# Maxima scores on two 64-row halves and two banks, with five banks in turn for units and tasks

## The chip, the cores and the metric

The kernel runs on one core of a Trainium2 chip. The metric is the device time of one execution in microseconds. Before the change it is 483.56 us, the median of 3 runs (483.06 to 484.73). Five engines work side by side on the core and are tied together by semaphores: TensorE (PE, with its weight loads shown as PEld), VectorE (DVE), ScalarE (ACT), GpSimd (POOL) and SyncE (SP), which issues nearly all DMAs. Each engine runs its own instructions in order.

## The reference

A gated block: cross attention and then a mixture of experts, both added to x behind a tanh gate. Cut to what matters:

```python
x = x + tanh(g_xattn[0]) * xattn(layernorm(x), ctx, ctx, mask, ...)   # 8 batches, 256 queries, 512 keys, E = 128
#   q = Q @ Wq.T + bq ; k = K @ Wk.T + bk ; v = V @ Wv.T + bv         # 16 heads of 8
#   scores = q k / sqrt(8), masked with -inf ; attn = softmax(scores) ; attn v ; @ Wo.T + bo
x = x + tanh(g_ffn[0]) * ffn(layernorm(x), ...)                       # 16 experts, top 4 of the router's softmax
#   hmid = gelu(x @ w1[e] + b1[e]) ; out += (hmid @ w2[e] + b2[e]) * combine[:, e]
```

## The kernel before

The work has two stages. The attention stage goes over 8 batches; the expert stage goes over 16 experts in two halves of the tokens and is not touched by the change.

**Heads and their layout.** The 16 heads of a batch go in G = 4 groups of HG = 4. The keys of a group lie in one of five buffers `k_pad[s]`, of 128 rows and four slabs of 512 keys. Slab `i` holds head `i` of the group in rows 32i to 32i + 31 and zeros in all others. The queries of the four heads are stacked in `q_stack`, 32 rows for each head. Products are made from fp32r parts, a high and a low half, which is why a head of 8 values takes up to 32 rows.

**Two kinds of score products.** The softmax needs the maximum of each row (a query and a head), and then the exponentials in transposed form (keys on partitions), since the product with the values wants them so.

- `scores(s)`, here called maxima scores, computes four heads of 128 queries against 512 keys: four matmuls of 32 rows each (row tiles of 32, which run side by side), into the four banks `sc` of PSUM (0 to 3). `row_max(s)` on VectorE reduces these four banks, 128 x 2048, to four maxima a query. There are B x BLOCKS = 64 of them. `scores(s)` waits by `max_done` until `row_max(s - 1)` has read the banks. They run LEAD = 5 blocks ahead.
- `minus_max(m)` (every four blocks) writes the negated maxima into `neg_m`, `transpose_max(m)` on TensorE turns them, and `shift(m)` on VectorE adds them to the queries as further rows: `q_shift`. So the second product comes out with the maximum already taken off.
- `scores_t(u)`, a unit, is one head against 2 x 128 keys: two matmuls of 128 rows (only 32 of which are not zero) and 256 columns into one bank. ScalarE's `exp(u)` takes it to `probs`. There are 256 units, four to a block.
- `values(n, kt)` multiplies `probs` with `v_one`: four matmuls of 32 output columns side by side, into bank 7.

**Blocks.** TensorE's program in `attention` (L1194 to L1241) is a loop over 64 blocks k, eight to a batch. Each block issues: two units, the transpose of maxima where one is due (blocks 3 and 7 of a batch), the maxima scores of block k + 5, two units, two `values`, and then one or two tasks that `passing(b, kk)` (L162) hands out. Tasks for ScalarE are xn_t, k, q, attn_t, x1_t and v; tasks for VectorE are heads_t0 and heads_t1 (finished by `normalise`), wo (`residual`), logits (`logits_out`) and max_t (`shift`). ScalarE's loop (L688 to L700) takes four exps, then the heads copy of each second block, then the task's copy. VectorE's loop (L960 to L992) takes the shift where one is due, `row_max`, `minus_max` after blocks 2 and 6, then the task, statistics of x1 in blocks 5 and 6 and, in batch 6, parts of the router.

**Banks.** Units and tasks share three banks `st` (4, 5, 6) in turn, in the order of the list `ORDER` (L178): `next_bank` waits until the user three places back has been read.

```python
scores_t(HG * k, masked)                      # L1217
scores_t(HG * k + 1, masked)
if name == "max_t":
    transpose_max(at, next_bank(name, at))
if k + LEAD < B * BLOCKS:
    scores(k + LEAD, masked)
scores_t(HG * k + 2, masked)
scores_t(HG * k + 3, masked)
```

All mask entries of these inputs are kept, so the branch with `masked=False` is the one that runs. The printed functions follow.

Of the kernel before, what the change touches and what calls it, by code (L numbers as in the profile page):

```python
# [31 lines left out]
BLOCKS = UNITS // HG  # L32
LEAD = 5
HALVES = 2 * B
# [31 lines left out]
def build(nc, t):  # L66

    ctx = ExitStack()
    with ctx:
# [86 lines left out]
        sc = banks[:, 0:4, :]  # L156
        st = [banks[:, n, :] for n in (4, 5, 6)]
# [21 lines left out]
        for k in range(B * BLOCKS):  # L179
            for_act, for_dve = passing(k // BLOCKS, k % BLOCKS)  # L180
            is_max = for_dve is not None and for_dve[0] == "max_t"
            ORDER += [("unit", HG * k), ("unit", HG * k + 1), for_dve if is_max else None, ("unit", HG * k + 2),
                      ("unit", HG * k + 3), for_act, None if is_max else for_dve]
# [3 lines left out]
        def bank_of(task, b):  # L187
# [4 lines left out]
            if (task, b) in place:  # L192
                return st[place[task, b] % 3]
# [253 lines left out]
        def _(pool):  # L447
            def bias_q(b):

                pool.wait_ge(ld_maskq[b % 2], 16 * (b // 2 + 1))  # L450
                if b >= 2:
                    pool.wait_ge(max_done, (b - 1) * BLOCKS)
# [12 lines left out]
            def x_plus_bo(b):  # L465
# [7 lines left out]
                pool.wait_ge(max_done, (b + 1) * BLOCKS)  # L473
# [118 lines left out]
        def _(act):  # L592
# [34 lines left out]
            def exp(u):  # L627
# [5 lines left out]
                kt, i = 2 * (j // 4), j % 4  # L633
# [54 lines left out]
            for k in range(B * BLOCKS):  # L688
                b, kk = k // BLOCKS, k % BLOCKS
                for j in range(HG):  # L690
                    exp(HG * k + j)
                if k and k % 2 == 0:
                    heads_copy(k // 2 - 1)
                task = passing(b, kk)[0]
                if task:
                    if task == ("v", 1):
                        act.wait_ge(v_zero[1], 2)
                    copies[task[0]](task[1])
                if b == B - 2 and kk == 1:
                    router_exp(0)  # L700
# [33 lines left out]
        def _(dve):  # L734
# [80 lines left out]
            def row_max(s):  # L815

                b, g, qt = s // BLOCKS, s % BLOCKS // 2, s % 2
                if s % BLOCKS == 0 and b >= 2:
                    dve.wait_ge(xbo_ok, b - 1)
                dve.wait_ge(sc_full, s + 1)  # L820
                dve.tensor_reduce(maxes[:, b % 2, qt, g, :], sc, AX_X, ALU.max).then_inc(max_done, 1)  # L821

            def minus_max(m):

                dve.wait_ge(max_done, 4 * (m + 1))
# [128 lines left out]
            for n in range(LEAD - 1):  # L954
                row_max(n)
            minus_max(0)
            shift(0)
            row_max(LEAD - 1)
            gated_bo()
            for k in range(B * BLOCKS):  # L960
# [5 lines left out]
                if n < B * BLOCKS:  # L966
                    row_max(n)
# [10 lines left out]
                if task == "logits":  # L978
                    logits_out(at)
# [11 lines left out]
                if b == B - 1 and kk == 6:  # L991
                    weights_out(0, [banks[:, 2, :], banks[:, 3, :]])  # L992
# [59 lines left out]
        def _(pe):  # L1052
# [323 lines left out]
```

## Time and profile before

| | us |
|---|---|
| median of 3 runs (lowest, highest) | 483.56 (483.06, 484.73) |
| profiled execution, its own time | 480.52 |
| its span, first to last instruction | 478.7 |
| PE busy | 428.6 (90%) |
| DVE busy | 374.7 (78%) |
| ACT busy | 319.0 (67%) |
| POOL busy | 143.8 (30%) |
| maxima reductions (`row_max`), 64 | 146.4 |
| exps of units, 256 | 138.1 |
| matmuls of units, 512 | 102.0 |
| matmuls of values, 1024 | 70.3 |
| matmuls of maxima scores, 256 | 35.0 |

How to read it: the four engines overlap, so the shares don't add up to one. Matmuls that run side by side are counted once in a busy time; their mean durations overlap. In a timeline the distance from one start to the next tells what a piece costs on an engine, which is less than the two durations suggest, since the end of one matmul overlaps the next. The attention stage lies between about 21 and 278 us of the span.

### The profile page before, as it was taken

Reading aid. Unit: us, or ns where it says so; the run is one execution under the profiler, and the core shown is the slowest. Engines: PE = TensorE matmul, PEld = TensorE weight load, DVE = VectorE, ACT = ScalarE, POOL = GpSimd, SP = SyncE. Lnnn points to the kernel's source line nnn. Section 1 sums busy time; section 2 is a strip of 40 time slices with the busy share of each in tenths; the row PEclk is TensorE's granted clock in tenths of the full one; section 3 lists DMA queues with packets and bytes.
Section 4 is the critical chain, followed back from the end, with each engine's and each line's share of the span. In section 5 each row is a group of like instructions: output and inputs, shape, how many; then the busy total and the mean of one; then the engine's idle time right before and its main releaser. Section 6 shows DMA issues by size and latency. Waiting matters only on the chain.

```text
span 478.7 us, 8158 instructions
## 1 busy us (share of the span) xinstructions
PE 428.6 (90%) x2908; PEld 299.4 (63%) x2908; DVE 374.7 (78%) x483; ACT 319.0 (67%) x483; POOL 143.8 (30%) x255
## 2 busy tenths in 40 slices
PE   4248899999999999999988999979999999999993
PEld 2024465656656556566555667756788888888882
DVE  5568866877878778788988149999788888888885
ACT  2313757767677676777747765876677777777771
POOL 6331244347547475457157440100000000000000
PEclk9999989999999999999989999999999999999998
DMA  8555644533464725656072075205265642323102
GB/s 270 175 148 163 171 120 134 146 105 106 129 201 146 227 79 165 181 155 209 24 221 110 2 233 214 88 1 176 74 195 192 201 137 88 93 110 103 48 0 90
DMA packets 42745, 64.96 MB, mean 136 GB/s; under 512 B 9696, under 2 KB 21360, under 8 KB 42512
## 3 DMA queue, kind: packets, MB, share of 16 engines
q1 hardware_dynamic: 41440, 63.75, 42.6%
q10 hardware_dynamic: 1264, 0.67, 0.5%
q8 instruction: 25, 0.41, 0.3%
q14 instruction: 16, 0.13, 0.1%
HBM read 47.49 MB, written 17.69 MB: 136 GB/s over the span
## 4 chain that ended last, share of the span: by engine, by line
PE 67%; DVE 20%; issue 4%; DMA 3%; ACT 3%; POOL 1%; SPq 1%; DVEq 0%; ACTq 0%; POOLq 0%
PE banks L1281 16%; PE banks L1173 11%; PE banks L1187 10%; DVE maxes L821 10%; PE banks L1157 6%; PE banks L1270 5%; PE banks L1268 5%; PE banks L1269 5%; DVE probs L1000 2%; DVE k_pad L1004 2%; PE banks L1081 2%; PE banks L1085 2%; DMA k_rows<-k_lo 1%; PE banks L1126 1%; DMA q_stack<-q_rows 1%
## 5 line engine op out<-in xcount | busy, mean ns | idle before, releaser
L821 DVE TENSOR_REDUCE maxes<-banks 128x4 f32<-128x2048 f32 x64 | 146.4, 2288 | 38.0 <-PE banks L1157 37.9
L634 ACT ACTIVATE probs<-banks 128x512 f32<-128x512 f32 x256 | 138.1, 601 | 44.5 <-PE banks L1173 42.9
L1173 PE MATMUL banks<-q_shift,k_pad 128*128 128x256 f32 x512 | 102.0, 319 | 4.6 <-ACT q_all L612 3.3
L1173 PEld LDWEIGHTS banks<-q_shift,k_pad 128*128 128x128 f32 x512 | 73.3, 197 | 28.5 <-issue 10.3
L1000 DVE TENSOR_TENSOR probs<-probs,v_one 128x1024 f32<-128x1024 f32 x64 | 78.3, 1225 | 13.5 <-ACT probs L706 12.4
L712 ACT ACTIVATE k_pad<-probs 128x1024 fp32r<-128x1024 f32 x64 | 68.0, 1062 | 29.3 <-PE banks L1281 18.2
L1004 DVE TENSOR_TENSOR k_pad<-probs,k_pad 128x1024 fp32r<-128x1024 f32 x64 | 78.9, 1233 | 7.3 <-ACT k_pad L712 1.8
L706 ACT ACTIVATE probs<-banks,b 128x1024 f32<-128x1024 f32 x64 | 71.3, 1116 | 17.2 <-PE banks L1270 17.2
L1187 PE MATMUL banks<-probs,v_one 128*32 128x256 f32 x1024 | 70.3, 393 | 0.0
L1281 PE MATMUL banks<-k_pad 128*128 128x512 f32 x192 | 49.6, 395 | 4.3 <-DVE k_pad L1004 4.3
L1281 PE MATMUL banks<-k_pad,w_hi 128*128 128x512 f32 x128 | 45.6, 397 | 0.1
L1157 PE MATMUL banks<-k_pad,q_stack 32*128 32x512 f32 x256 | 35.0, 535 | 11.7 <-DVE maxes L821 6.8
L1281 PEld LDWEIGHTS banks<-k_pad 128*128 128x128 f32 x192 | 35.7, 188 | 13.8 <-DVE k_pad L1004 5.6
L1187 PEld LDWEIGHTS banks<-probs,v_one 128*32 128x32 f32 x1024 | 27.1, 110 | 20.5 <-issue 1.3
L1281 PEld LDWEIGHTS banks<-k_pad,w_hi 128*128 128x128 f32 x128 | 24.1, 188 | 6.6 <-DVE k_pad L1004 1.0
L1157 PEld LDWEIGHTS banks<-k_pad,q_stack 32*128 32x128 f32 x256 | 13.4, 196 | 22.7 <-DVE maxes L821 7.6
L1268 PE MATMUL banks<-h_lo,w_hi 128*128 128x512 f32 x64 | 25.6, 400 | 0.0
L1270 PE MATMUL banks<-h_hi,k_pad 128*128 128x512 f32 x64 | 25.4, 397 | 0.0
L1268 PE MATMUL banks<-h_lo,k_pad 128*128 128x512 f32 x64 | 25.4, 397 | 0.0
L1281 PE MATMUL banks<-k_pad,w_lo 128*128 128x512 f32 x64 | 25.3, 396 | 0.0
L1269 PE MATMUL banks<-h_hi,k_pad 128*128 128x512 f32 x64 | 25.3, 395 | 0.0
L1270 PE MATMUL banks<-h_hi,w_hi 128*128 128x512 f32 x64 | 25.3, 395 | 0.0
(141 smaller groups left out, 505.0 us busy)
## 6 DMA issues: line engine op xcount, KB each, us to landing
v_one<-expert_weights SPq DMA_DIRECT2D x32, 512.0 KB, 3.7
k_pad<-k_rows SPq DMA_DIRECT2D x128, 64.0 KB, 2.4
k_rows<-k_hi SPq DMA_DIRECT2D x16, 256.0 KB, 3.0
q_stack<-q_rows SPq DMA_DIRECT2D x32, 128.0 KB
w_raw<-in_experts SPq DMA_DIRECT2D x16, 256.0 KB, 4.2
k_pad<-w_kept SPq DMA_DIRECT2D x16, 256.0 KB, 5.0
w_kept<-w_hi SPq DMA_DIRECT2D x12, 256.0 KB, 3.7
w_kept<-w_lo SPq DMA_DIRECT2D x12, 256.0 KB, 4.3
```

What stands on the lines that cost most here:

```text
L634: act.activation(probs[:, kt:kt + 2, i, :], bank_of("unit", u).rearrange("p (k q) -> p k q", k=2), ACT.Exp, scale=SCALE).then_inc(exp_done, 1)
L706: act.activation(gel[v % 2], hid[v % 2].rearrange("p a c -> p (a c)"), ACT.Gelu, bias=b1[:, e, mt:mt + 1]).then_inc(gelu_ok, 1)
L712: act.activation(g_hi[:, v % 2, :], gw[v % 2], ACT.Copy).then_inc(g_hi_ok, 1)
L821: dve.tensor_reduce(maxes[:, b % 2, qt, g, :], sc, AX_X, ALU.max).then_inc(max_done, 1)
L1000: dve.tensor_tensor(gw[v % 2], gel[v % 2], cw[v // MT % CWBUFS], ALU.mult).then_inc(gw_ok, 1)
L1004: dve.tensor_tensor(g_lo[:, v % 2, :], gw[v % 2], g_hi[:, v % 2, :].bitcast(F32), ALU.subtract).then_inc(g_lo_ok, 1)
L1157: last = pe.matmul(sc[:, i, :], q_stack[tile, b % 2, g, qt * P:(qt + 1) * P], k_pad[s // 2 % KBUFS][tile, i, :], start=not masked, stop=True)
L1173: last = pe.matmul(bank[:, s * NQ:(s + 1) * NQ], k_pad[u // 8 % KBUFS][:, i, (kt + s) * P:(kt + s + 1) * P], q_shift[:, u // 16 % 2, g % 2 ...
L1187: last = pe.matmul(ov[R * i:R * (i + 1), :], v_one[:, b % 2, kt, HG * i + g, :], probs[:, kt, i, :], start=kt == 0, stop=kt == KT - 1)
L1268: pe.matmul(hid[v % 2][:, c, :], high[:, w], h_lo[:, h], start=True, stop=False)
L1270: last = pe.matmul(hid[v % 2][:, c, :], high[:, w], h_hi[:, h], start=False, stop=True)
L1281: last = pe.matmul(out, wt[:, w], gt[:, v % 2, g], start=False, stop=True, skip_group_check=True)
```

## The change

The change does this:

- `scores` becomes a product of half a block: two matmuls of 64 rows each, for heads `s % 2` and `s % 2 + 2` of the group, into the two banks `sc` (now 0 and 1). There are 128 of them. Each still waits for the reduction just before it. `row_max` reduces two banks, 128 x 1024, into every second column of the maxima.
- `scores_t` handles two units at once. They use the upper and the lower 64 rows (heads in the order SIDE = 0, 2, 1, 3), each with a bank of its own, with their matmuls alternating.
- `st` has five banks (2 to 6), and a bank waits for the user five places back.
- A block's order on TensorE becomes: two units, maxima scores of the first pair, transpose of maxima, tasks, two units, maxima scores of the second pair, values. On ScalarE: two exps, the task's copy, two exps, the heads copy. On VectorE: shift, first reduction, the part of the task that reads PSUM, second reduction, `minus_max`, statistics.
- The counts of `max_done` are doubled wherever they are waited for.

The diff, cut to its core (the order list, `exp`'s index, the counts of two GpSimd waits and the banks of the transposed router weights follow the same pattern):

```diff
-        sc = banks[:, 0:4, :]
-        st = [banks[:, n, :] for n in (4, 5, 6)]
+        sc = banks[:, 0:2, :]
+        st = [banks[:, n, :] for n in (2, 3, 4, 5, 6)]
...
-                for j in range(HG):
-                    exp(HG * k + j)
-                if k and k % 2 == 0:
-                    heads_copy(k // 2 - 1)
+                exp(HG * k)
+                exp(HG * k + 1)
                 task = passing(b, kk)[0]
...
+                exp(HG * k + 2)
+                exp(HG * k + 3)
+                if k and k % 2 == 0:
+                    heads_copy(k // 2 - 1)
...
                 dve.wait_ge(sc_full, s + 1)
-                dve.tensor_reduce(maxes[:, b % 2, qt, g, :], sc, AX_X, ALU.max).then_inc(max_done, 1)
+                dve.tensor_reduce(maxes[:, b % 2, qt, g, s % 2::2], sc, AX_X, ALU.max).then_inc(max_done, 1)
...
                 if n < B * BLOCKS:
-                    row_max(n)
-                    if n % 4 == 3:
-                        minus_max(n // 4)
+                    row_max(2 * n)
                 if task.startswith("heads_t"):
                     normalise(at, int(task[-1]))
                 if task == "wo":
                     residual(at)
+                if task == "logits":
+                    logits_out(at)
+                if n < B * BLOCKS:
+                    row_max(2 * n + 1)
+                    if n % 4 == 3:
+                        minus_max(n // 4)
+                if task == "wo":
                     x1_statistics(at, 0)
...
                 n = place[task, b]
-                if n >= 3:
-                    pe.wait_ge(*taken(*ORDER[n - 3]))
-                return st[n % 3]
+                if n >= len(st):
+                    pe.wait_ge(*taken(*ORDER[n - len(st)]))
+                return st[n % len(st)]
...
                 wait(pe, max_done, s)
...
-                for i in range(HG):
-                    tile = slice(R * i, R * (i + 1))
-                    last = pe.matmul(sc[:, i, :], q_stack[tile, b % 2, g, qt * P:(qt + 1) * P], k_pad[s // 2 % KBUFS][tile, i, :],
+                for half in range(2):
+                    i, tile = 2 * half + s % 2, slice(2 * R * half, 2 * R * (half + 1))
+                    last = pe.matmul(sc[:, half, :], q_stack[tile, b % 2, g, qt * P:(qt + 1) * P], k_pad[n % KBUFS][tile, i, :],
                                      start=not masked, stop=True)
                 last.then_inc(sc_full, 1)
...
-                bank = next_bank("unit", u)
+                pair = [(SIDE[u % HG], next_bank("unit", u)), (SIDE[u % HG + 1], next_bank("unit", u + 1))]
...
                 for s in range(2):
-                    last = pe.matmul(bank[:, s * NQ:(s + 1) * NQ],
-                                     k_pad[u // 8 % KBUFS][:, i, (kt + s) * P:(kt + s + 1) * P],
-                                     q_shift[:, u // 16 % 2, g % 2, :], start=not masked, stop=not masked or s == 1)
-                last.then_inc(st_full, 1)
+                    for i, bank in pair:
+                        tile = slice(2 * R * (i // 2), 2 * R * (i // 2 + 1))
+                        last = pe.matmul(bank[:, s * NQ:(s + 1) * NQ],
+                                         k_pad[u // 8 % KBUFS][tile, i, (kt + s) * P:(kt + s + 1) * P],
+                                         q_shift[tile, u // 16 % 2, g % 2, :], start=not masked, stop=not masked or s == 1)
+                        if s:
+                            last.then_inc(st_full, 1)
...
                     scores_t(HG * k, masked)
-                    scores_t(HG * k + 1, masked)
+                    if k + LEAD < B * BLOCKS:
+                        scores(2 * (k + LEAD), masked)
                     if name == "max_t":
                         transpose_max(at, next_bank(name, at))
-                    if k + LEAD < B * BLOCKS:
-                        scores(k + LEAD, masked)
-                    scores_t(HG * k + 2, masked)
-                    scores_t(HG * k + 3, masked)
-                    if k % 2:
-                        values(k // 2, 0)
-                        values(k // 2, 1)
...
+                    scores_t(HG * k + 2, masked)
+                    if k + LEAD < B * BLOCKS:
+                        scores(2 * (k + LEAD) + 1, masked)
+                    if k % 2:
+                        values(k // 2, 0)
+                        values(k // 2, 1)
```

## Rows read from the trace of the kernel before

**Rows 1.** Stages: length, busy time (instructions) of PE, PEld, DVE, ACT, POOL; granted clock; DMA.
```profile
20.90:71.50 50.60, 40.06 (x260) 23.22 (x260) 38.51 (x59) 21.43 (x42) 13.23 (x16) 0.97 0.55 150
71.50:190.30 118.80, 112.50 (x1050) 72.23 (x1048) 91.20 (x103) 85.07 (x171) 65.08 (x126) 1.00 0.49 144
190.30:220.10 29.80, 28.38 (x266) 18.28 (x264) 22.82 (x26) 21.38 (x44) 15.93 (x32) 1.00 0.53 159
220.10:251.10 31.00, 28.03 (x260) 17.95 (x258) 28.16 (x50) 20.14 (x42) 14.74 (x30) 0.94 0.50 157
```

**Rows 2.** Timeline, TensorE, one block with tasks: start, us, engine, line, what, count.
```profile
188.83 1.16 PE L1085 MATMUL banks<-wqkvo,ctx_t 128*128 128x128 f32 x8
...
192.80 0.72 PE L1173 MATMUL banks<-q_shift,k_pad 128*128 128x256 f32 x4
193.45 0.50 PE L1157 MATMUL banks<-k_pad,q_stack 32*128 32x512 f32 x4
193.88 0.74 PE L1173 MATMUL banks<-q_shift,k_pad 128*128 128x256 f32 x4
194.55 1.07 PE L1187 MATMUL banks<-probs,v_one 128*32 128x256 f32 x16
195.55 1.13 PE L1081 MATMUL banks<-ctx_t,wqkvo 128*128 128x512 f32 x2
196.51 0.60 PE L1092 MATMUL banks<-ident,out_g 128*128 128x128 f32 x4
196.87 1.09 PE L1173 MATMUL banks<-q_shift,k_pad 128*128 128x256 f32 x4
```

**Rows 3.** Timeline, all engines: a round from reduction to scores to reduction.
```profile
203.35 2.28 DVE L821 TENSOR_REDUCE maxes<-banks 128x4 f32<-128x2048 f32 x1
...
205.68 0.19 PEld L1157 LDWEIGHTS banks<-k_pad,q_stack 32*128 32x128 f32 x4 [0.24 <-DVE maxes L821]
...
206.24 2.29 DVE L821 TENSOR_REDUCE maxes<-banks 128x4 f32<-128x2048 f32 x1 [0.61 <-PE banks L1157]
```

**Rows 4.** Groups of VectorE: line, what, shapes, count, busy, mean ns, idle before.
```profile
L840 DVE TENSOR_TENSOR q_shift<-banks,q_stack 128x512 fp32r<-128x512 f32 x8 | 5.5, 691 | 5.8 <-PE banks L1126 5.8
...
L1000 DVE TENSOR_TENSOR probs<-probs,v_one 128x1024 f32<-128x1024 f32 x18 | 21.9, 1222 | 3.1 <-ACT probs L706 2.0
```

**Rows 5.** Timelines of VectorE and TensorE around the shift of a block 7.
```profile
212.39 0.49 DVE L768 BATCH_NORM_STATS2 stats<-x 128x6 f32<-128x128 f32 x2
...
213.27 2.28 DVE L821 TENSOR_REDUCE maxes<-banks 128x4 f32<-128x2048 f32 x1
...
215.81 0.19 DVE L833 TENSOR_TENSOR neg_m<-maxes,neg_m 128x16 fp32r<-128x16 f32 x1
...
216.15 0.44 PE L1126 MATMUL banks<-ident_r,neg_m 128*128 128x128 f32 x2 [0.62 <-DVE logits L864]
...
216.62 0.69 DVE L840 TENSOR_TENSOR q_shift<-banks,q_stack 128x512 fp32r<-128x512 f32 x1 [0.46 <-PE banks L1126]
```

**Rows 6.** Timelines of TensorE and VectorE, start of the stage and batch 0.
```profile
24.33 0.80 PE L1157 MATMUL banks<-k_pad,q_stack 32*128 32x512 f32 x4 [0.47 <-DVE maxes L821]
...
25.18 2.29 DVE L821 TENSOR_REDUCE maxes<-banks 128x4 f32<-128x2048 f32 x1 [0.91 <-PE banks L1157]
...
45.20 2.41 DVE L741 BATCH_NORM_STATS2 stats<-x_sb 128x6 f32<-128x128 f32 x12
...
57.23 0.17 DVE L759 SCALAR_TENSOR_TENSOR rstd<-rstd 128x12 f32<-128x12 f32 x1
```

**Rows 7.** Timeline of TensorE, long waits, and one stage of 1 us.
```profile
245.63 0.48 PE L1126 MATMUL banks<-ident_r,neg_m 128*128 128x128 f32 x2 [1.91 <-DVE logits L864]
...
247.93 1.72 PE L1187 MATMUL banks<-probs,v_one 128*32 128x256 f32 x16
...
248.00:249.00 1.00, 1.00 (x12) 0.53 (x16) 1.00 (x1) 0.69 (x2) 0.76 (x4) 0.50 0.79 299
...
261.96 0.44 PE L1126 MATMUL banks<-ident_r,neg_m 128*128 128x128 f32 x2 [1.42 <-DVE attn L849]
```

More of the change, by code:

```diff
@@ L451, in bias_q @@
                 if b >= 2:
-                    pool.wait_ge(max_done, (b - 1) * BLOCKS)
+                    pool.wait_ge(max_done, (b - 1) * PAIRS)
                     pool.wait_ge(maskq_ok, b - 1)
@@ L953, in _ @@
             dve.wait_ge(minus_ok, 3)
-            for n in range(LEAD - 1):
-                row_max(n)
+            for s in range(2 * (LEAD - 1)):
+                row_max(s)
             minus_max(0)
             shift(0)
-            row_max(LEAD - 1)
+            row_max(2 * LEAD - 2)
+            row_max(2 * LEAD - 1)
             gated_bo()
@@ L991, in _ @@
                 if b == B - 1 and kk == 6:
-                    weights_out(0, [banks[:, 2, :], banks[:, 3, :]])
+                    weights_out(0, [banks[:, 0, :], banks[:, 1, :]])
             def weigh(v):
@@ L1149, in scores @@
                         pe.wait_ge(ld_q0[g], 16)
-                    pe.wait_ge(ld_k[s // 2 % KBUFS], 64 * (s // 2 // KBUFS + 1))
+                    pe.wait_ge(ld_k[n % KBUFS], 64 * (n // KBUFS + 1))
                 wait(pe, max_done, s)
                 if masked:
-                    for i in range(HG):
-                        pe.matmul(sc[:, i, :], ident_b[:, :], maskq[:, b % 2, qt, :], start=True, stop=False)
-                for i in range(HG):
-                    tile = slice(R * i, R * (i + 1))
-                    last = pe.matmul(sc[:, i, :], q_stack[tile, b % 2, g, qt * P:(qt + 1) * P], k_pad[s // 2 % KBUFS][tile, i, :],
+                    for half in range(2):
+                        pe.matmul(sc[:, half, :], ident_b[:, :], maskq[:, b % 2, qt, :], start=True, stop=False)
+                for half in range(2):
+                    i, tile = 2 * half + s % 2, slice(2 * R * half, 2 * R * (half + 1))
+                    last = pe.matmul(sc[:, half, :], q_stack[tile, b % 2, g, qt * P:(qt + 1) * P], k_pad[n % KBUFS][tile, i, :],
                                      start=not masked, stop=True)
@@ L1167, in scores_t @@
                         pe.wait_ge(maskt_ok, b + 1)
[L1168 removed]
+                pair = [(SIDE[u % HG], next_bank("unit", u)), (SIDE[u % HG + 1], next_bank("unit", u + 1))]
                 if masked:
[L1170 to L1171 removed]
+                    for _, bank in pair:
+                        pe.matmul(bank, ident_b[:, :], maskt[:, b % 2, kt:kt + 2, :].rearrange("p k q -> p (k q)"),
+                                  start=True, stop=False)
                 for s in range(2):
[L1173 to L1176 removed]
+                    for i, bank in pair:
[5 more added lines that the diff above has]
+                            last.then_inc(st_full, 1)
             def values(n, kt):
@@ L1207, in attention @@
                 for n in range(LEAD - 1):
-                    scores(n, masked)
+                    scores(2 * n, masked)
+                    scores(2 * n + 1, masked)
                     second_batch(n)
@@ L1212, in attention @@
                 transpose_max(0, next_bank("max_t", 0))
-                scores(LEAD - 1, masked)
+                scores(2 * LEAD - 2, masked)
+                scores(2 * LEAD - 1, masked)
                 for k in range(B * BLOCKS):
@@ L1238, in attention @@
                         tasks[name](at, next_bank(name, at))
+                    scores_t(HG * k + 2, masked)
[4 more added lines that the diff above has]
+                        values(k // 2, 1)
+                    elif k:
+                        values(k // 2 - 1, 2)
+                        values(k // 2 - 1, 3)
                     if k == B * BLOCKS - 3:
-                        pe.wait_ge(max_done, B * BLOCKS)
-                        transpose_weights(0, [banks[:, 2, :], banks[:, 3, :]])
+                        pe.wait_ge(max_done, B * PAIRS)
+                        transpose_weights(0, [banks[:, 0, :], banks[:, 1, :]])
             pe.wait_ge(ld_w, 16)
```

33 lines of the change are left out of this document (14 added, 19 removed).

## The prediction

> **What bounds the kernel now.** The sum is made against the profiled execution (span 478.7 us, 480.5 us with what lies around it; the median of three runs is 483.6 us, 0.6% more). I first read the table of stages, to see which engine has no slack: from 71.5 to 190.3 us, four batches of eight blocks in 118.8 us or 29.7 us a batch, TensorE is busy 112.5 us, VectorE 91.2 and ScalarE 85.1 [rows 1]. So in the attention stage TensorE bounds: 28.1 us of work a batch and 1.6 us of waits, while VectorE has some 7 us idle.
>
> Next comes the timeline of TensorE for one block, where the distance from start to start is what a piece costs [rows 2]: first two units 0.65 us, maxima scores 0.43, last two units 0.67, values 1.00, together 2.75; then tasks (k 0.96, a heads transpose 0.36). Four matmuls of a pair of units with 0.12 us each would be 0.47; the other 0.2 us stands wherever the tile shape changes (units to scores, scores to units, units to values).
>
> Last I read the loop that this engine hides [rows 3]: the reduction ends at 205.63, TensorE's next weight load for scores starts at 205.68, and the next reduction at 206.24. That is 0.05 + 0.56 + 2.28 = 2.89 us a round. There is one round in a block of 3.7 us, so the loop has 0.8 us of slack; here TensorE was just held by it for 0.24 us.
>
> **The change part by part.** *Units in pairs on halves.* A pair becomes two rounds of two matmuls side by side, 0.24 us instead of 0.47. The maxima scores become two rounds of 512 columns; a round streams in some 0.21 us (0.43 less a shape change of 0.2), with no shape change next to units. Per block: 2 x 0.24 + 2 x 0.21 + values 1.0 + three changes of shape (into the tasks, out of them, into values) 0.6 = 2.5 us against 2.75. A batch is 8 x 2.75 = 22.0 us of these pieces now and 20.0 then; the other 28.1 - 22.0 = 6.1 us are tasks and stay. TensorE's work falls from 28.1 to 26.1 us a batch. Nothing in the trace shows two 64-row matmuls side by side; the nearest is the four of 32 rows that share 0.51 us [rows 2], so I take full overlap, and no overlap at the other end.
>
> *Five banks for units and tasks.* A reused bank is five users back, not three, which can take away most of the 1.6 us of waits, such as 0.62 us ahead of the transpose of maxima, whose bank still held the logits [rows 5]. At best a batch is 26 us: 3.7 us x 7.5 batches = 28 us saved, if nothing else binds. I take these waits as gone; the loop below is longer than they are.
>
> *Two banks behind the maxima scores.* This is the part that decides. Four banks filled and reduced at once become two banks filled and reduced twice; the wait for `max_done` is still on the reduction just before, so nothing of a round overlaps with the next. A reduction of 1024 columns: 2048 take 2.29 us, 512 of the shift 0.69 and 1024 of a multiply 1.22 [rows 3, 4], a straight line with 0.155 us fixed, so 1.22 us. The filling costs 0.56 from weight load to reduction whatever the number of tiles (its parts stream side by side). A round is 0.05 + 0.56 + 1.22 = 1.83 us, and a block has two: 3.66 us, where before it was 2.89.
>
> Against it stands TensorE's own work between rounds. From the second scores to the next first: 0.21 + 0.2 + 1.0 + 0.24 = 1.65, below 1.83. From first to second: 0.21 + 0.2 + tasks + 0.2 + 0.24 = 0.85 + tasks; that beats 1.83 in block 1 (k and heads, 1.32: 2.15 us) and in block 7 (the v projection, 1.16 us busy at 188.83 [rows 2], and the transpose of maxima: up to 2.3), where the shift takes longer still, see below. So the loop sets the pace: 16 x 1.83 = 29.3, plus 0.3 for block 1.
>
> *VectorE's other work* has a gap of 0.61 us in each round (0.05 + 0.56). Normalise (0.55), residual (0.48) and logits (0.18) are put between the two reductions and fit. Statistics of x1 take 0.88 us (212.39 to 213.27) [rows 5]: 0.27 more than fits. The shift is the dear one. It comes ahead of the first reduction of blocks 3 and 7 and waits for the transpose of maxima, which is queued on TensorE behind scores and needs `minus_max`. In the trace the reduction ends at 215.55, `minus_max` at 216.00, and from the transpose's start to the shift's start is 0.47 us [rows 5]. Now: reduction end + 0.5 to the transpose, + 0.47, + 0.61 for the shift = 1.58 against the usual 0.61, so 0.97 us twice a batch = 1.9. Queued behind the delayed reduction are the second scores, and behind these on TensorE values and the next units. Before, this cost sat in VectorE's slack.
>
> *A batch:* 29.3 + 0.3 + 0.3 + 1.9 = 31.8 us, against 29.7. Five batches (blocks 8 to 47): +10.5.
>
> *Batch 6 with the router.* VectorE is busy 28.2 us there against 22.8 the batch before [rows 1]: 5.4 us in six pieces after a block's last reduction. About 2 us fits in gaps, 3.4 is added: 35.2 against 31.0, +4.2. Before, this too was slack.
>
> *Start and batch 0.* TensorE runs at half speed until 48 us: from scores to reduction 0.85 us (24.33 to 25.18) [rows 6], a round 1.22 + 0.06 + 0.85 = 2.13. Eight rounds, one of 2.8 with the k projection in it, ahead of the first `minus_max`: 17.7 us against 4 x (0.85 + 2.29 + 0.06) = 12.8. The two next rounds add 2.1 us to 3.2: together +5.9. Then batch 0, which before is what is left of the stage: 50.6 [rows 1] less 12.8, 3.2 and 1.9 for the first maxima, 32.7. Now: 16 rounds of 1.83 (four slow ones, +1.2), the shift 1.9, statistics of x on VectorE, which exceed gaps by 1.8, 0.4 and 1.6 us (12 at 45.20; the root steps end at 57.40) [rows 6], and 1.1 for block 1's k projection at half speed: 37.3, +4.6. Together +10.5.
>
> *The end.* Blocks 56 to 58 add 2.3 us; the last five blocks have no maxima scores and are set by TensorE and by ScalarE's four exps, gaining up to 2 us. The experts are untouched. Net 0.
>
> *The sum:* 480.5 + 10.5 + 4.2 + 10.5 = 505.7, and with 0.6% for the median 509 us.
>
> A bound: were the filling only 0.46 us (weights loaded early), a round is 1.73; 0.1 x 16 x 7.5 = 12 us less, 497.
>
> **The rivals.** (1) *Faster.* The bound stays TensorE's work. It decides if a round takes under 1.6 us, so that 26 us a batch remain: 483.6 - 28 = 455. For it: TensorE is busy 95% of the stage. Against: the three terms of a round are each measured, and 1.22 is fixed by column count. 0.11. Between (rounds of 1.65 to 1.72, 480 to 494): 0.06, a third of it within 0.3%.
>
> (2) *The clock falls.* TensorE now waits up to 1.4 us between the scores of block 3. After a wait of 1.91 us at 245.63 the granted clock fell from 2.4 to 1.2 GHz for over 3 us (0.50 of full in the slice 248 to 249), and values took 1.72 us for 1.07; after a wait of 1.42 (261.96) it stayed [rows 7]. Each fall makes two rounds TensorE-bound at half speed, about 1.7 us. Once a batch or in bad blocks, 6 to 12 times: 10 to 20 us more, 519 to 529. 0.15.
>
> (3) *Weights don't load under the other round of the same half.* A load and its stream are then in series, about 0.18 + 0.11 a round: a pair of units costs 0.58, second to first scores 1.99, and block 1 and 7 lose 0.3: +1.6 us a batch, 521. Against: full-array units follow each other at 0.12 us with loads of the same rows [rows 2]. The Trainium skill, page "TensorE: Matmul & The Clock Gate", section "The mechanism", says that a weight load overlaps matmuls in flight only where the row group differs, which speaks for this case; the trace of full-array units does not agree. 0.08.
>
> (4) *The change doesn't do what it says:* two halves run one after the other. Scores need 0.77 to the reduction, a round 2.04, second to first scores 2.1: about +3.9 us a batch beyond the forecast, 537. 0.05.
>
> **How the numbers follow.** Forecast (loop-bound, 500 to 516) 0.55; the others as given. Likeliest: 509. The range 495 to 528 goes 2 us below the bound of 497 (scatter of the stages that I costed at zero) and up to the falling clock; it leaves out rival 1, rival 4 and most of the case between. A change under 0.3% can't be told from none. Faster: rival 1 and a little of the case between, 0.12; same 0.02; slower 0.86.
>
> **What would show it.** Reductions of 1.22 us, 1.83 us apart, 128 of them. VectorE's wait for scores near 0.5 us before nearly each, and TensorE's wait for `maxes`, small now, at some 0.2 to 1 us in each block. TensorE busy well under 95% of the stage. First reduction of blocks 3 and 7 about 1 us late, behind the shift. In the chain of waits the reduction has far more than now. The granted clock in 2 us steps tells rival 2; pairs of units at 0.24 us tell rivals 3 and 4. Wrong altogether, if the distance between reductions is below 1.6 us.

## The result and the profile after

The changed kernel takes 512.12 us, the median of 4 runs (511.01 to 514.29); the kernel before takes 483.31 us (4 runs, 481.13 to 484.73). The ratio is 1.0612 with a 95% interval of 1.0569 to 1.0655: 6% slower. The forecast was 509. Of the kernels below, e2 has two runs and e8 and e9 have one that lie over 1.5% above the fastest of the same kernel; these slow runs are left out of times and ratios. The profiled execution took 512.17 us with a span of 510.4, 31.7 us more than before.

The page of the kernel after, its totals, its chain of waits by engine and by line, and the groups of the two changed stages (busy, mean ns | idle time before them and what ended it):

```profile
PE 438.8 (86%) x2908; PEld 285.9 (56%) x2908; DVE 383.0 (75%) x547; ACT 320.1 (63%) x483; POOL 144.3 (28%) x255
...
PE 64%; DVE 25%; issue 5%; DMA 3%; POOL 1%; ACT 1%; SPq 1%; DVEq 0%; ACTq 0%; POOLq 0%
...
L825 DVE TENSOR_REDUCE maxes<-banks 128x2 f32<-128x1024 f32 x128 | 156.6, 1223 | 65.0 <-PE banks L1166 63.5
...
L1166 PE MATMUL banks<-k_pad,q_stack 64*128 64x512 f32 x256 | 68.5, 528 | 45.4 <-DVE maxes L825 41.2
...
L1185 PE MATMUL banks<-q_shift,k_pad 64*128 64x256 f32 x512 | 67.4, 344 | 0.0
```

The same two groups in the kernel before:

```profile
L821 DVE TENSOR_REDUCE maxes<-banks 128x4 f32<-128x2048 f32 x64 | 146.4, 2288 | 38.0 <-PE banks L1157 37.9
...
L1157 PE MATMUL banks<-k_pad,q_stack 32*128 32x512 f32 x256 | 35.0, 535 | 11.7 <-DVE maxes L821 6.8
```

The reductions cost only 10 us more, but VectorE's idle time ahead of them grew from 38.0 to 65.0 us, and TensorE's ahead of the scores from 11.7 to 45.4. Each waits for the other in turn: that is the loop, and the step on VectorE in it has grown in the chain (before, VectorE held 20% of the chain). TensorE's own score work fell: units from 102.0 to 67.4 us busy.

Stages of the kernel after, cut at the shift of each block 7, so one batch a row (length, then busy time of PE, PEld, DVE, ACT, POOL; granted clock; DMA):

```profile
78.99:112.35 33.36, 28.46 (x258) 15.72 (x258) 23.90 (x33) 20.71 (x42) 11.00 (x17) 0.95 0.40 116
112.35:145.24 32.89, 29.73 (x266) 16.69 (x266) 23.99 (x34) 21.70 (x44) 17.58 (x34) 0.95 0.33 98
145.24:177.35 32.11, 28.63 (x266) 16.02 (x266) 23.97 (x34) 21.50 (x44) 17.54 (x34) 1.00 0.49 155
177.35:210.28 32.93, 29.77 (x266) 16.67 (x266) 23.98 (x35) 21.61 (x44) 17.58 (x34) 0.95 0.49 148
210.28:242.49 32.21, 28.62 (x266) 16.02 (x266) 24.11 (x34) 21.50 (x44) 16.05 (x32) 1.00 0.46 145
242.49:277.66 35.17, 29.32 (x260) 16.38 (x260) 29.32 (x59) 20.67 (x42) 14.14 (x31) 0.91 0.44 132
```

A batch took 29.7 us before [rows 1]. It takes 32.1 or 32.2 where the granted clock stays at 1.00, and 32.9 to 33.4 where it falls for a while. TensorE is idle some 3.5 us of it. This understates its slack: in front of each wait the whole record of the last matmul counts as busy (0.50 us for a pair of units, where the next piece could start after 0.34). In the runs below in which it seldom waits, the same instructions keep TensorE busy for 26.1 us a batch, not 28.6. With the same marks in the kernel before, this is where the 31.7 us are:

| part | forecast | measured |
|---|---|---|
| to the shift of batch 0's block 7 (68.00, now 78.99) | +10.5 | +11.0 |
| five batches (148.6, now 163.5) | +10.5 | +14.9 |
| batch 6 with the router (30.6, now 35.2) | +4.2 | +4.6 |
| the rest | 0 | +1.2 |

The loop itself, in VectorE's timeline of the kernel after (the end of a batch, its shift, and the next rounds):

```profile
175.08 1.22 DVE L825 TENSOR_REDUCE maxes<-banks 128x2 f32<-128x1024 f32 x1 [0.50 <-PE banks L1166]
...
177.35 0.69 DVE L844 TENSOR_TENSOR q_shift<-banks,q_stack 128x512 fp32r<-128x512 f32 x1 [0.54 <-PE banks L1134]
177.96 1.22 DVE L825 TENSOR_REDUCE maxes<-banks 128x2 f32<-128x1024 f32 x1
179.78 1.23 DVE L825 TENSOR_REDUCE maxes<-banks 128x2 f32<-128x1024 f32 x1 [0.60 <-PE banks L1166]
181.60 1.23 DVE L825 TENSOR_REDUCE maxes<-banks 128x2 f32<-128x1024 f32 x1 [0.60 <-PE banks L1166]
183.42 1.22 DVE L825 TENSOR_REDUCE maxes<-banks 128x2 f32<-128x1024 f32 x1 [0.60 <-PE banks L1166]
185.34 1.22 DVE L825 TENSOR_REDUCE maxes<-banks 128x2 f32<-128x1024 f32 x1 [0.69 <-PE banks L1166]
...
187.51 1.23 DVE L825 TENSOR_REDUCE maxes<-banks 128x2 f32<-128x1024 f32 x1
```

Reductions of 1.22 us stand 1.82 us apart and wait 0.60 for scores; once in two blocks it is 1.92, and in block 1 2.17. At the shift, from one reduction's end (176.30) to the next one's start (177.96) are 1.66 us instead of 0.60; at the shift of block 3 they are 1.80. And TensorE, in the same rounds (PEld: the weight loads of the first scores of block 1):

```profile
182.88 0.50 PE L1166 MATMUL banks<-k_pad,q_stack 64*128 64x512 f32 x2 [0.53 <-DVE maxes L825]
183.31 1.07 PE L1200 MATMUL banks<-probs,v_one 128*32 128x256 f32 x16
184.31 0.50 PE L1185 MATMUL banks<-q_shift,k_pad 64*128 64x256 f32 x4
...
184.76 0.21 PEld L1166 LDWEIGHTS banks<-k_pad,q_stack 64*128 64x128 f32 x2 [0.15 <-issue]
...
184.79 0.51 PE L1166 MATMUL banks<-k_pad,q_stack 64*128 64x512 f32 x2
...
186.72 0.51 PE L1185 MATMUL banks<-q_shift,k_pad 64*128 64x256 f32 x4
187.06 0.40 PE L1166 MATMUL banks<-k_pad,q_stack 64*128 64x512 f32 x2
```

From the second scores of block 0 (182.88) to the first of block 1 (184.79) are 0.43 + 1.00 + 0.48 = 1.91 us, more than the loop's 1.82. The profile puts down no wait for the reduction there, but it is close: with the 0.34 us that the pair of units takes at 186.72 the scores could have started at 184.65, and the reduction ended at 184.64 (183.42 + 1.22). Their weight loads begin at 184.76, 0.12 us after that end; in the rounds of 1.82 us it is 0.05.

### The profile page after: what moved, and what is told of

Same layout as the page of the kernel before. It is cut to its first block, busy times and chain, and to the rows that moved or that the text cites. A ratio compares the mean times of both kernels' runs of the same rounds, so it can differ in the third digit from the quotient of the medians.

```text
span 510.4 us, 8333 instructions
## 1 busy us (share of the span) xinstructions
PE 438.8 (86%) x2908; PEld 285.9 (56%) x2908; DVE 383.0 (75%) x547; ACT 320.1 (63%) x483; POOL 144.3 (28%) x255
## 4 chain that ended last, share of the span: by engine, by line
PE 64%; DVE 25%; issue 5%; DMA 3%; POOL 1%; ACT 1%; SPq 1%; DVEq 0%; ACTq 0%; POOLq 0%
DVE maxes L825 15%; PE banks L1296 15%; PE banks L1166 11%; PE banks L1200 10%; PE banks L1185 6%; PE banks L1283 5%; PE banks L1285 5%; PE banks L1284 5%; PE banks L1089 2%; DVE k_pad L1012 2%; DVE probs L1008 2%; PE banks L1134 1%; DMA k_rows<-k_lo 1%; DVE q_shift L844 1%; PE banks L1100 1%
## 5 line engine op out<-in xcount | busy, mean ns | idle before, releaser
L825 DVE TENSOR_REDUCE maxes<-banks 128x2 f32<-128x1024 f32 x128 | 156.6, 1223 | 65.0 <-PE banks L1166 63.5
L1166 PE MATMUL banks<-k_pad,q_stack 64*128 64x512 f32 x256 | 68.5, 528 | 45.4 <-DVE maxes L825 41.2
L1200 PE MATMUL banks<-probs,v_one 128*32 128x256 f32 x1024 | 74.1, 410 | 0.0
L1185 PE MATMUL banks<-q_shift,k_pad 64*128 64x256 f32 x512 | 67.4, 344 | 0.0
L1166 PEld LDWEIGHTS banks<-k_pad,q_stack 64*128 64x128 f32 x256 | 27.4, 204 | 67.2 <-DVE maxes L825 54.4
L1185 PEld LDWEIGHTS banks<-q_shift,k_pad 64*128 64x128 f32 x512 | 42.4, 200 | 38.7 <-issue 26.8
L644 ACT ACTIVATE out_g<-banks 128x256 f32<-128x256 f32 x32 | 12.4, 386 | 27.9 <-PE banks L1200 27.9
L1296 PEld LDWEIGHTS banks<-k_pad,w_hi 128*128 128x128 f32 x128 | 24.4, 190 | 6.1 <-DVE k_pad L1012 0.3
L1283 PE MATMUL banks<-h_lo,w_hi 128*128 128x512 f32 x64 | 26.1, 407 | 0.0
L1284 PE MATMUL banks<-h_hi,w_lo 128*128 128x512 f32 x64 | 25.6, 400 | 0.0
L1285 PE MATMUL banks<-h_hi,k_pad 128*128 128x512 f32 x64 | 25.4, 397 | 0.0
```

The costliest lines, as they stand in the source:

```text
L825: dve.tensor_reduce(maxes[:, b % 2, qt, g, s % 2::2], sc, AX_X, ALU.max).then_inc(max_done, 1)
L1166: last = pe.matmul(sc[:, half, :], q_stack[tile, b % 2, g, qt * P:(qt + 1) * P], k_pad[n % KBUFS][tile, i, :], start=not masked, stop=True)
L1185: last = pe.matmul(bank[:, s * NQ:(s + 1) * NQ], k_pad[u // 8 % KBUFS][tile, i, (kt + s) * P:(kt + s + 1) * P], q_shift[tile, u // 16 % 2, ...
L1200: last = pe.matmul(ov[R * i:R * (i + 1), :], v_one[:, b % 2, kt, HG * i + g, :], probs[:, kt, i, :], start=kt == 0, stop=kt == KT - 1)
L1283: pe.matmul(hid[v % 2][:, c, :], high[:, w], h_lo[:, h], start=True, stop=False)
L1285: last = pe.matmul(hid[v % 2][:, c, :], high[:, w], h_hi[:, h], start=False, stop=True)
```

## The experiments

The theory: the loop with one pair of banks, twice a block, is the bound, and the shift in it costs some 2 us a batch. Rivals: the new order of the blocks, the halves themselves (units or scores), the five banks, or the clock. Kernels are compared with runs of the kernel before beside them (medians 482.1 to 482.9). "A batch" is a stage in the middle, from shift to shift. Diffs are against the kernel after unless stated.

**A second pair of banks (e1).** Units and tasks keep the three banks of before.

```diff
-        sc = banks[:, 0:2, :]
-        st = [banks[:, n, :] for n in (2, 3, 4, 5, 6)]
+        sc = [banks[:, 0:2, :], banks[:, 2:4, :]]
+        st = [banks[:, n, :] for n in (4, 5, 6)]
...
-                wait(pe, max_done, s)
+                wait(pe, max_done, s - 1)
```

> The changed kernel, with a second pair of banks behind the maxima scores (four banks, used in turn; units and tasks are left with three), so that a round no longer waits for the reduction just before it but for the one before that. Theory (the loop of one pair of banks sets the pace, 16 rounds of 1.83 us a batch): the loop is gone, TensorE bounds again with about 28 to 29 us a batch against 32.9 measured, 462 to 480 us. Rival (the time comes from 64 more instructions on VectorE with 0.155 us fixed each, or from the new order of tasks and values): stays above 500. Rival (clock falls are the cause): falls vanish only if the waits do; alone they are worth 5 us or less.

Measured: 480.49 us (10 runs), ratio 0.9967 (0.9927 to 1.0008), a hair outside the 462 to 480. Its stage, and TensorE's waits of units for exps from 75 us on (us in total, times, longest):

```profile
154.94:184.60 29.66, 26.04 (x265) 15.13 (x265) 23.63 (x34) 21.66 (x44) 17.50 (x34) 1.00 0.57 165
```

```profile
PE banks L1185 <- ACT probs L636: 15.8, 32, 0.7
```

All 29 us of the loss are gone, with the 128 reductions and the new order kept, so the single pair was the cause. But nothing is gained: TensorE's work is 2 us a batch shorter (26.04), and units wait about as long (15.8 us in some six batches) for a bank that an exp has yet to read.

**The maxima of half the keys (e6).** Banks as in the kernel after; the reduction reads 256 of the 512 columns of each bank.

```diff
-                dve.tensor_reduce(maxes[:, b % 2, qt, g, s % 2::2], sc, AX_X, ALU.max).then_inc(max_done, 1)
+                dve.tensor_reduce(maxes[:, b % 2, qt, g, s % 2::2], sc[:, :, 0:CH // 2], AX_X, ALU.max).then_inc(max_done, 1)
```

> The changed kernel with the reduction over only the first 256 of each bank's 512 columns, so that the maxima are those of half the keys: a term of the round is cut from 1.22 to 0.69 us with the same count of instructions, banks and order. Theory: a round is 1.30 us, below TensorE's 1.75 us of work per half block; the loop does not bind and the time falls to 465 to 485 us. Rival (fixed cost of 128 reductions or the order): at most 64 x 0 = nothing of the fixed part goes, 505 or more.

Measured: 466.36 us (4 runs), ratio 0.9669 (0.9605 to 0.9732). A round of VectorE, and the stage:

```profile
153.21 0.69 DVE L825 TENSOR_REDUCE maxes<-banks 128x2 f32<-128x512 f32 x1 [0.97 <-PE banks L1166]
154.50 0.69 DVE L825 TENSOR_REDUCE maxes<-banks 128x2 f32<-128x512 f32 x1 [0.60 <-PE banks L1166]
```

```profile
122.78:149.67 26.89, 26.18 (x266) 15.21 (x266) 15.61 (x35) 21.18 (x44) 17.50 (x34) 1.00 0.62 185
```

With a round of 1.29 us the loop fits between TensorE's pieces, and TensorE is busy 97% of the batch. The kernel is then 16 us faster than the kernel before, with the same count of reductions, the same banks and the same order, so the length of the round is what made it slower. What shorter reductions alone would give the kernel before was not run; how much of the 16 us is due to banks, order and halves isn't shown. It is also the condition of rival 1 of the prediction, brought about by leaving work out.

**The shift behind the first reduction (e5).**

```diff
-                if task == "max_t":
-                    shift(at)
                 n = k + LEAD
                 if n < B * BLOCKS:
                     row_max(2 * n)
+                if task == "max_t":
+                    shift(at)
```

> The changed kernel with the shift moved behind the first reduction of its block, nothing else. Theory: the reduction no longer waits for the transpose of maxima, 0.97 us twice a batch, and the longest wait of TensorE, after which the clock fell, goes as well: 14 us less and some 3 for the clock, 492 to 500 us. Rival (VectorE's total work, not its order, sets the pace): unchanged within 2 us at 512.

Measured: 496.26 us (4 runs), ratio 1.0282 (1.0219 to 1.0344); a batch is 30.27 us. VectorE's timeline:

```profile
170.06 1.23 DVE L825 TENSOR_REDUCE maxes<-banks 128x2 f32<-128x1024 f32 x1 [0.17 <-PE banks L1166]
171.21 0.68 DVE L844 TENSOR_TENSOR q_shift<-banks,q_stack 128x512 fp32r<-128x512 f32 x1
172.06 1.23 DVE L825 TENSOR_REDUCE maxes<-banks 128x2 f32<-128x1024 f32 x1 [0.18 <-PE banks L1166]
```

The reduction starts while the transpose of maxima is still on its way, and the shift fills the gap between two reductions. That is 1.84 us a batch less than the 32.11 of after (1.94 was the sum), 14 us in 7.5 batches. The five middle batches take 151.3 us instead of 163.5; of these 12.2 us, 2.7 are falls of the clock, which stays at 1.00 here. So of the 29 us lost, 15.9, or half, hang on one instruction's place.

**Three banks for units and tasks (e2).**

```diff
-        st = [banks[:, n, :] for n in (2, 3, 4, 5, 6)]
+        st = [banks[:, n, :] for n in (4, 5, 6)]
```

> The changed kernel with three banks in turn for units and tasks as before (two of the eight stay idle). Theory: what five banks save on TensorE lies in the shadow of the loop, 510 to 516 us. Rival (the five banks already hold part of the loss back): the 1.6 us of waits a batch come back in full, 524.

Measured: 513.12 and 518.18 us, one inside the expected 510 to 516 and one above, against 511.0 to 514.3 for the kernel after. By times alone it isn't clear that it is slower. The trace (of the run of 518.18) is clearer: where the clock stays at 1.00, a batch takes 32.63 or 32.83 us, some 0.6 more than after, an estimated 4 us in 7.5 batches. TensorE's timeline:

```profile
182.50 0.50 PE L1185 MATMUL banks<-q_shift,k_pad 64*128 64x256 f32 x4 [0.50 <-ACT probs L636]
182.94 0.50 PE L1166 MATMUL banks<-k_pad,q_stack 64*128 64x512 f32 x2
```

The second pair of units waits 0.50 us for its banks, and the second scores are queued behind it. So a wait for a bank can stand in the loop and not beside it, because the units come ahead of the scores on TensorE. The rival of 524, all waits back in full, is not seen.

**Units as products of 128 rows (e3).**

```diff
                 for s in range(2):
                     for i, bank in pair:
-                        tile = slice(2 * R * (i // 2), 2 * R * (i // 2 + 1))
...
-                                         k_pad[u // 8 % KBUFS][tile, i, (kt + s) * P:(kt + s + 1) * P],
-                                         q_shift[tile, u // 16 % 2, g % 2, :], start=not masked, stop=not masked or s == 1)
+                                         k_pad[u // 8 % KBUFS][:, i, (kt + s) * P:(kt + s + 1) * P],
+                                         q_shift[:, u // 16 % 2, g % 2, :], start=not masked, stop=not masked or s == 1)
```

(The two loops are swapped as well, so that a unit's matmuls stand together.)

> The changed kernel with its units as full products of 128 rows again, one after the other in the changed order of heads; everything else stays. Theory (the loop of 1.83 us sets the pace, and TensorE's work between rounds lies just under it): the slower units and the shape changes around them lift that work from about 1.9 to 2.1 us, so it costs 6 to 14 us: 518 to 526. Rival (halves are worth nothing at all here, wholly in the loop's shadow): 512 within 2. Rival (halves already save what TensorE-bound work would give, 0.5 us a block and more): 540 or above.

Measured: 521.3 us (4 runs), ratio 1.082 (1.0776 to 1.0865):

```profile
176.32 0.50 PE L1166 MATMUL banks<-k_pad,q_stack 64*128 64x512 f32 x2 [0.21 <-DVE maxes L825]
...
177.75 0.74 PE L1184 MATMUL banks<-q_shift,k_pad 128*128 128x256 f32 x4
178.42 0.50 PE L1166 MATMUL banks<-k_pad,q_stack 64*128 64x512 f32 x2
```

Second to first scores is now 2.10 us, well over the loop. The halves of the units therefore help in the kernel after, by 9 us, as expected (518 to 526); they are no part of the loss.

**Units on halves alone (e4).** The kernel before, with its order, its maxima scores in four banks and its three banks for units; only the new `scores_t`:

```diff
                     scores_t(HG * k, masked)
-                    scores_t(HG * k + 1, masked)
...
                     scores_t(HG * k + 2, masked)
-                    scores_t(HG * k + 3, masked)
```

> The kernel before with the units' pairs on halves alone: four banks and 32-row tiles behind the maxima scores, three banks for units and tasks, the old order. The loop is one round of 2.89 us a block and does not bind. Theory: TensorE's work falls by 0.2 us a pair, 2.5 to 3 us a batch; but a pair takes two of three banks at once, and the run with two pairs of banks showed TensorE waiting for exps by this, so part is given back: 29 us a batch, 470 to 482 us. Rival (the pairs are what slowed the changed kernel): above 490.

Measured: 487.44 us (4 runs), ratio 1.0125 (1.0091 to 1.0159), a miss with the sign wrong. Its timeline of TensorE and its stage:

```profile
184.52 0.51 PE L1158 MATMUL banks<-k_pad,q_stack 32*128 32x512 f32 x4
185.49 0.51 PE L1177 MATMUL banks<-q_shift,k_pad 64*128 64x256 f32 x4 [0.46 <-ACT probs L635]
```

```profile
161.74:192.43 30.69, 26.03 (x268) 14.92 (x268) 22.83 (x27) 21.67 (x44) 17.48 (x34) 1.00 0.54 160
```

TensorE's work fell by 2.1 us a batch and the batch grew by 1.0. A pair wants two of the three banks before its first matmul, where single units wanted one after the other; from 72 to 240 us matmuls of units stand still for exps for 13.4 us in all, and the kernel before shows no such wait. The Trainium skill, page "TensorEngine Tiling (Array Packing)", section "Gotcha 1: PSUM Pressure", says that different row tiles write to different PSUM banks and that row tiling therefore presses on PSUM. The trace agrees; its price is, for one, the 0.46 us in front of the second pair.

**Pairs and the new order, maxima scores as before (e8).** Four banks and one reduction of 2048 columns a block; three banks for the rest.

```diff
-        sc = banks[:, 0:2, :]
-        st = [banks[:, n, :] for n in (2, 3, 4, 5, 6)]
+        sc = banks[:, 0:4, :]
+        st = [banks[:, n, :] for n in (4, 5, 6)]
...
-                        scores(2 * (k + LEAD), masked)
+                        scores(k + LEAD, masked)
...
-                    if k + LEAD < B * BLOCKS:
-                        scores(2 * (k + LEAD) + 1, masked)
```

> The changed kernel (pairs on halves, its order of tasks and values) with the maxima scores as before: one product of four heads on 32-row tiles into four banks, one reduction of 2048 columns a block, three banks for units and tasks. Theory: without the two-bank loop the new order costs nothing, within 5 us of the old order with pairs: 468 to 485. Rival (values last and tasks in the middle are what costs): 495 or more.

Measured: 482.51 us (9 runs), ratio 0.9997 (0.9958 to 1.0037); middle batches of 28.6 to 29.2 us, and 30.2 and 30.5 where the clock fell; TensorE busy 26.04 in one of 29.00. Against e4 the order is worth 5 us, so the order isn't what lost the time; the loop run twice a block is.

**Two pairs and the late shift (e7).** e1 with e5's edit.

> Two pairs of banks behind the maxima scores (480.5 us) and the shift behind the first reduction. With two pairs the reduction is not waited for at once, so the late shift should matter less than the 16 us that it gave with one pair: 474 to 480 us. If the order on VectorE had been the whole cause, it would give the same 16 us: 465.

Measured: 492.31 us (4 runs), ratio 1.0228 (1.0197 to 1.0259), 12 us worse than e1 and a miss of 474 to 480:

```profile
209.13 0.50 PE L1185 MATMUL banks<-q_shift,k_pad 64*128 64x256 f32 x4 [1.16 <-DVE q_shift L844]
```

The shift also frees the bank of the transposed maxima. With three banks in turn the next pair of units wants that bank at once, and waits 1.16 us for it. A middle batch is 1.1 us longer than in e1 (30.76 against 29.66), which makes some 5.5 of the 12 us; batch 6 (34.95 against 30.86) and the stretch up to the end of batch 0 (70.05 against 66.68) hold most of the rest, and what grew in them wasn't looked into. The same edit gained 16 us with one pair of banks and five for the rest and lost 12 with two pairs and three.

**Three single banks in turn for maxima scores, four for the rest (e9).** A product waits only for the reduction that is three places back; two reductions of 512 columns take the place of one of 1024.

```diff
-        sc = banks[:, 0:2, :]
-        st = [banks[:, n, :] for n in (2, 3, 4, 5, 6)]
+        sc = [banks[:, n, :] for n in (0, 1, 2)]
+        st = [banks[:, n, :] for n in (3, 4, 5, 6)]
...
-                dve.wait_ge(sc_full, s + 1)
-                dve.tensor_reduce(maxes[:, b % 2, qt, g, s % 2::2], sc, AX_X, ALU.max).then_inc(max_done, 1)
+                for half in range(2):
+                    j, i = 2 * s + half, 2 * half + s % 2
+                    dve.wait_ge(sc_full, j + 1)
+                    dve.tensor_reduce(maxes[:, b % 2, qt, g, i:i + 1], sc[j % 3], AX_X, ALU.max).then_inc(max_done, 1)
...
-                wait(pe, max_done, s)
...
+                    wait(pe, max_done, j - 2)
```

> The changed kernel with three banks, each on its own, behind the maxima scores and four for units and tasks: a product waits for the reduction three back, and each reduction takes one bank (512 columns, 0.69 us, 0.61 from start to start behind another). Theory: the loop of one pair is what cost, and three banks hide 0.61 us of filling under the reductions that run, while four banks spare most of the bank waits that held the run with two pairs at 480.5 us. VectorE then has 32 x 0.61 to 0.69 us and 4.9 of other work a batch, 24.4 to 27, TensorE 26 to 27: 27 to 28.5 us a batch, 463 to 477 us. Rival (twice as many reductions, each with a fixed 0.155 us, make VectorE the bound and undo it): 490 or more.

Measured: 475.35 us (3 runs), ratio 0.9857 (0.9781 to 0.9934), inside the expected 463 to 477; a batch is 28.4 us.

**e9 with the late shift (e10).**

> The same with the shift behind the first reduction of its block. With two pairs of banks a late shift cost 12 us: the units that reuse its bank three places on waited for it. With four places that wait is shorter and the first reduction no longer waits for the transpose of maxima: within 4 us of the kernel with three single banks, either way. If a late shift is bad by itself, 8 us or more above it; if the wait ahead of the first reduction still matters, 8 us or more below.

Measured: 471.12 us (4 runs, 465.80 to 472.58), ratio 0.9773 (0.9710 to 0.9836), 4.2 us below e9, at the edge of the expected 4. Its stage, and rounds of TensorE (PEld: the weight loads of the scores at 182.64) and of VectorE:

```profile
150.33:177.45 27.12, 26.07 (x266) 15.19 (x266) 24.39 (x51) 21.37 (x43) 17.52 (x34) 1.00 0.60 181
```

```profile
182.30 0.50 PE L1186 MATMUL banks<-q_shift,k_pad 64*128 64x256 f32 x4
...
182.52 0.28 PE L1186 MATMUL banks<-q_shift,k_pad 64*128 64x256 f32 x2
...
182.53 0.19 PEld L1167 LDWEIGHTS banks<-k_pad,q_stack 64*128 64x128 f32 x2
...
182.64 0.40 PE L1167 MATMUL banks<-k_pad,q_stack 64*128 64x512 f32 x2
```

(The two matmuls at 182.52 are the second round of the four at 182.30.)

```profile
180.13 2.53 DVE L827 TENSOR_REDUCE maxes<-banks 128x1 f32<-128x512 f32 x4 [0.38 <-PE banks L1167]
```

TensorE works 26.07 of 27.12 us, and these scores don't wait for a reduction: it is faster than both kernels, with the same seven banks. VectorE reads one bank while TensorE fills another, which two banks used as one can't do.

## Why the prediction was right, and where it was off

The forecast of 509 us, slower by the loop, held: the measured 512.12 is inside the range.

- *A round is 1.83 us, twice a block.* Right: 1.82 between reductions of 1.22. That it is the cause is shown by e1, e6, e8, e9 and e10, which lift it in different ways and lose the loss; a batch costs 29.7, 26.9, 29.0, 28.4 and 27.1 us in them at full clock.
- *TensorE's work falls to 26.1 us a batch.* Right, where it could run: 26.0 to 26.2 in e1, e4, e6 and e10.
- *A pair of units is 0.24 us, "full overlap".* Mis-sized. Where nothing waits it is 0.34: 0.22 from the first round to the second and 0.12 from there to the scores (182.30, 182.52 and 182.64 in e10). So second to first scores is 0.43 + 1.00 + 0.34 = 1.77 us, not 1.65, and only 0.05 under the loop. In the odd blocks of the kernel after it came to 1.91, with 0.48 for the pair; but in the odd blocks of e6 and e10, where the reduction is over earlier, the pair takes 0.34 as well. So the 0.48 is no cost of the pair. It goes with a reduction that ends just as the scores could start, and why the loads then begin 0.12 us after its end and not 0.05 wasn't found. In blocks 1 and 5 this lengthens a round to 1.91; in 3 and 7 it is part of the late shift. That TensorE's work still came out at 26.1 means that the changes of shape cost less than the 0.6 us a block put there; they weren't measured apart, and that the two errors cancel is luck.
- *The five banks' waits "taken as gone; the loop below is longer than they are".* The second half was wrong in part: in e2 such waits stand in the loop, and its batches are some 0.6 us longer at full clock.
- *The shift, 0.97 us twice a batch.* Right in kind and a little small: from reduction's end to reduction it was 1.66 us in block 7 and 1.80 in block 3, forecast 1.58 in both, 0.3 us a batch more. With the odd blocks 1 and 5 this is the difference between 31.8 forecast and 32.1 to 32.2. Moving it, in e5, gave 1.84 us a batch.
- *Start and batch 0, +10.5; batch 6, +4.2.* Measured +11.0 and +4.6. The cold rounds stood 2.12 us apart (2.13 forecast), one of them 2.73 (2.8). The words on the two rounds that follow don't give the sum, but the numbers do: 2 x 2.13 less 3.2 is 1.06, and with 17.7 less 12.8 that is the 5.9 used. The half speed at the start is read from durations (scores 0.80 us at 24.33 [rows 6], 0.50 at 193.45 [rows 2]); the granted clock of that stage reads 0.97 [rows 1] and doesn't show it.
- *Rival 2, the clock falls.* Partly true on top of the forecast: in three of five batches, 0.7 to 1.2 us each, 2.7 us together. With 1.7 us for the late shifts and the odd blocks this is the +4.4 by which the five batches missed.
- *Rival 1, TensorE's work stays the bound.* It needed a round under 1.6 us. e6 gave that and reached 466, not 455: a middle batch gained 2.8 us, which in 7.5 batches would be 21 us, and 16 were measured. The start and batch 0 gained nothing (the shift of batch 0's block 7 is at 68.26 us against 68.00). With the full reduction it falls.
- *Rival 3, weight loads don't overlap on the same half.* Falls as a whole, though one step fits it. In series a pair would take 0.58 us; from the pair's start to the scores' start are 0.34 (182.30 to 182.64 in e10), and both of its rounds and the scores use the same row groups. The scores' loads begin with the second round (182.53) and are hidden under it; the step from the first round to the second, 0.22 us, is long enough for a load in series. By the rule that the prediction named, of the Trainium skill, page "TensorE: Matmul & The Clock Gate", section "The mechanism", a load overlaps matmuls in flight only where the row group differs; for the scores' loads the trace does not agree.
- *Rival 4, the halves one after the other.* Falls: scores start 0.54 us ahead of their reduction, not 0.77.

## What to carry to other kernels

When a stage that fills PSUM and is read from it with one buffer is cut in two, price the whole round (fill, reduce, both semaphores) times the new count, and compare it with the other engine's work between rounds: here 2 x 1.83 against 2.89 us, though the work itself got less. Try banks that go round one by one rather than in pairs (475.4 and 471.1 us against 480.5; this also left a fourth bank for units and tasks, and the two weren't measured apart), and ask of each wait for a bank what is queued behind it. Before an instruction that frees a bank is moved, look who is next to use that bank: the same edit gained 16 us with one layout of the banks, lost 12 with another and gained 4 with a third.

## What the runs showed of the hardware that was not expected

The clock. In block 3 of each middle batch TensorE stands still for 1.24 us, while the shift holds back a reduction. At 97.06, 130.46 and 195.46 us the granted clock fell after it; at 163.32 and 228.48 it did not. Before, it had stayed up after 1.42 us and fallen after 1.91 [rows 7]. TensorE's timeline of the kernel after, twice, and the stages right behind:

```profile
163.32 0.50 PE L1166 MATMUL banks<-k_pad,q_stack 64*128 64x512 f32 x2 [1.24 <-DVE maxes L825]
163.75 1.07 PE L1200 MATMUL banks<-probs,v_one 128*32 128x256 f32 x16
...
195.46 0.50 PE L1166 MATMUL banks<-k_pad,q_stack 64*128 64x512 f32 x2 [1.24 <-DVE maxes L825]
195.89 1.54 PE L1200 MATMUL banks<-probs,v_one 128*32 128x256 f32 x16
```

```profile
164.00:165.00 1.00, 1.00 (x20) 0.50 (x12) 1.00 (x1) 0.00 (x0) 0.92 (x2) 1.00 0.43 131
...
197.00:198.00 1.00, 1.00 (x11) 0.64 (x6) 0.23 (x1) 0.00 (x0) 1.00 (x2) 0.50 0.70 152
```

The same values took 1.07 us at 2.4 GHz and 1.54 where the clock went to 1.2 GHz (granted 0.50). Nor does the length of a wait tell when the clock falls. In e3 TensorE waited 1.20 us in block 3 of five batches, and the granted clock stayed at 1.00 throughout; in e8 it fell although no wait of TensorE between 142 and 153 us is longer than 0.49 us:

```profile
81.00:251.00 170.00, 154.88 (x1314) 96.13 (x1314) 119.73 (x169) 107.40 (x214) 79.53 (x147) 1.00 0.43 127
```

```profile
154.00:156.00 2.00, 2.00 (x14) 1.25 (x11) 0.08 (x2) 1.47 (x3) 1.35 (x7) 0.50 0.27 96
```

So what brings a fall about stays open, and with it what part of the 2.7 us in the kernel after the waits caused.

The reduction of PSUM follows its columns closely: 512, 1024 and 2048 took 0.69, 1.22 and 2.29 us. Cutting one of 2048 into two costs 0.15 us of VectorE's busy time, and as the second starts before the first is quite done, four of 512 took 2.53 us together (e10) against 2.29 for one of 2048. So single banks cost VectorE little; it was busy 24.4 us of a batch in e10 against 24.0 in the kernel after.
